# A new order of instructions on every engine, with joint chains of moments, in a linear-attention transformer kernel

## The edit

- A step of the eight now has one joint call of `moments` for the second norm of the step before and the first norm of this one (half 1), in which the instructions of both chains alternate; each chain keeps its waits. In all the orders, joint calls stand where two norms are taken up together; `hidden_moments` goes into the same function.
- The orders of PE, DVE and ACT are new in every step; the repeated body begins at t = 3 instead of 2, and steps 1 and 2 have orders of their own. The tables that say which PSUM tile is used are new.
- Half 0 of the input is loaded in two DMAs issued from ACT's queue, no longer from SyncE's behind the weights, and its high part is made in two instructions; the first product waits for the first of them only.
- The exp and ln table is loaded at ACT's start. In step 7, `exp_tables` is called once instead of three times.
- POOL no longer makes the high and low parts of halves 2 and 3: ACT makes the high ones, DVE the low ones. POOL instead does the last `with_constant` that DVE did; DVE does one `shifted` that POOL did.
- The last steps end with half 3 of the tokens where they ended with half 2.

The work is the same apart from the loads named above. The core of the diff:

```diff
-            load_x(0)
+
             load_x(1)
...
         def first_high(eng, p):
             n, q = p // 2, p % 2
             c = cols(n, q)
+            if p == 0:
+
+                eng.wait_ge(half_loaded, 16)
+                eng.tensor_copy(xh[:, 0:BANK], x[:, 0:BANK]).then_inc(b_ready, 1)
+                eng.wait_ge(x_loaded[p], 16)
+                eng.tensor_copy(xh[:, BANK:PAIR], x[:, BANK:PAIR]).then_inc(x_hi["2"][q], 1)
+                return
...
-            first_high(pool, 2)
-            first_low(pool, 2)
-            first_high(pool, 3)
-            first_low(pool, 3)
             shifted(pool, 1)
-            shifted(pool, 0)
+            with_constant(pool, 1)
             shifted(pool, 2)
+            shifted(pool, 3)
             with_constant(pool, 0)
-            with_constant(pool, 1)
-            shifted(pool, 3)
             with_constant(pool, 2)
+            with_constant(pool, 3)
...
+            act.dma_start(x[:, 0:BANK], x_in[:, 0:BANK]).then_inc(half_loaded, 16)
+            act.dma_start(x[:, BANK:PAIR], x_in[:, BANK:PAIR]).then_inc(x_loaded[0], 16)
+            exp_tables()
             act.wait_ge(vec_in, 16)
             act.wait_ge(b_ready, 2)
             key_neg(0, 0)
-            exp_tables()
             key_exp(0, 0)
+            query_neg(0, 1)
+            query_exp(0, 1)
+            first_high_of(2)
             key_neg(0, 1)
             key_exp(0, 1)
+            first_high_of(3)
             query_neg(0, 0)
-            query_neg(0, 1)
-            query_exp(0, 1)
             query_exp(0, 0)
-            key_neg(1, 1)
+            key_neg(1, 0)
+            key_exp(1, 0)
             share_log(0, 1)
-            key_exp(1, 1)
             share(0, 1)
             share_log(0, 0)
+            share(0, 0)
             gelu_once(0, 1)
             gelu_twice(0, 1)
+            gelu_once(0, 0)
+            gelu_twice(0, 0)
...
+
+            for t in range(3, STEPS - 1):
                 key_neg(t, 1)
                 exp_tables()
                 key_exp(t, 1)
                 key_neg(t, 0)
                 key_exp(t, 0)
+                query_neg(t, 0)
+                query_exp(t, 0)
                 query_neg(t, 1)
                 query_exp(t, 1)
-                query_neg(t, 0)
-                query_exp(t, 0)
+                share_log(t, 0)
+                share(t, 0)
                 share_log(t, 1)
                 share(t, 1)
-                share_log(t, 0)
-                share(t, 0)
                 gelu_down(t, 1)
                 gelu_once(t, 1)
                 gelu_twice(t, 1)
+                gelu_up(t - 1, 0, 0)
                 gelu_once(t, 0)
+                gelu_up(t - 1, 0, 1)
                 gelu_twice(t, 0)
-                gelu_up(t - 1, 0, 0)
-                gelu_up(t - 1, 0, 1)
                 gelu_up(t - 1, 0, 2)
                 gelu_up(t - 1, 0, 3)
+                rows("1", t, 1, 1)
+                rows("1", t, 1, 0)
                 rows("2", t, 1, 0)
                 rows("2", t, 1, 1)
-                rows("1", t, 1, 1)
-                rows("1", t, 1, 0)
                 gelu_down(t, 0)
                 whole("1", t, 1)
-                rows("1", t, 0, 0)
+                whole("2", t, 1)
                 high("2", t, 1)
-                whole("2", t, 1)
                 whole("1", t, 0)
                 gelu_up(t, 1, 0)
                 gelu_up(t, 1, 1)
                 gelu_up(t, 1, 2)
-                rows("2", t, 0, 1)
+                rows("2", t, 0, 0)
                 gelu_up(t, 1, 3)
...
             key_neg(7, 1)
             exp_tables()
             key_exp(7, 1)
+            query_neg(7, 1)
+            query_exp(7, 1)
             key_neg(7, 0)
             key_exp(7, 0)
-            gelu_up(6, 0, 0)
             query_neg(7, 0)
-            exp_tables()
             query_exp(7, 0)
-            query_neg(7, 1)
-            query_exp(7, 1)
+            share_log(7, 1)
+            share(7, 1)
             share_log(7, 0)
             share(7, 0)
             gelu_down(7, 1)
+            gelu_once(7, 1)
+            gelu_twice(7, 1)
+            gelu_up(6, 0, 0)
             gelu_once(7, 0)
             gelu_twice(7, 0)
             gelu_up(6, 0, 1)
             gelu_up(6, 0, 2)
             gelu_up(6, 0, 3)
-            exp_tables()
-            share_log(7, 1)
-            share(7, 1)
...
+            def moments(*norms):
+                work_of = {n: norm_work(*n) for n in norms}
+                for n in norms:
+                    k, t, p = n[:3]
+                    done, base, (rstd, shift, m, v, a, b) = work_of[n]
+                    if k == "g":
...
+                    else:
+                        even, odd, even2, odd2 = (stats[k][:, home(k, t, p), :, c] for c in (1, 4, 2, 5))
+                        dve.wait_ge(stats_ready[k][p], call_of(k, t) + 1)
+                        dve.tensor_tensor(a, even, odd, ALU.subtract).then_inc(done, 1)
+                        dve.tensor_tensor(b, even2, odd2, ALU.add).then_inc(done, 1)
+                        dve.tensor_tensor(m, even, odd, ALU.add).then_inc(done, 1)
+                        work_of[n] = done, base + 3, (rstd, shift, m, v, a, b)
+                for n in norms:
+                    done, base, (rstd, shift, m, v, a, b) = work_of[n]
+                    if n[0] == "g":
+                        dve.wait_ge(done, base)
+                        dve.scalar_tensor_tensor(a, m, -1.0, m, ALU.mult, ALU.mult).then_inc(done, 1)
+                    else:
+                        dve.wait_ge(done, base - 2)
+                        dve.scalar_tensor_tensor(a, a, P / 4.0, a, ALU.mult, ALU.mult).then_inc(done, 1)
+                for n in norms:
+                    done, base, (rstd, shift, m, v, a, b) = work_of[n]
+                    dve.wait_ge(done, base + 1)
+                    if n[0] == "g":
+                        dve.tensor_tensor(v, a, b, ALU.add).then_inc(done, 1)
+                    else:
+                        eps = BLOCK_EPS if n[0] in "12" else OUTER_EPS
+                        dve.scalar_tensor_tensor(v, b, P * eps, a, ALU.add, ALU.add).then_inc(done, 1)
+                rsqrt_of([(w[0], w[1] + 2, w[2], 1.0 if n[0] == "g" else float(P) ** 0.5) for n, w in work_of.items()])
+                for n in norms:
+                    done, base, (rstd, shift, m, v, a, b) = work_of[n]
+                    dve.wait_ge(done, base + 10)
+                    if n[0] != "g":
+                        dve.scalar_tensor_tensor(shift, m, -0.5, rstd, ALU.mult, ALU.mult).then_inc(done, 1)
+            def rsqrt_of(values):
+                for done, base, (out, shift, m, v, f, r), scale in values:
+                    dve.wait_ge(done, base)
+                    dve.tensor_scalar(r.bitcast(I32), v.bitcast(I32), -0.5, float(0x5F3759DF), ALU.mult,
+                                      ALU.add).then_inc(done, 1)
+                for done, base, (out, shift, m, v, f, r), scale in values:
+                    dve.wait_ge(done, base + 1)
+                    dve.tensor_tensor(f, r, r, ALU.mult).then_inc(done, 1)
+                for done, base, (out, shift, m, v, f, r), scale in values:
+                    dve.wait_ge(done, base + 2)
+                    dve.scalar_tensor_tensor(f, f, -0.5 * (0.375 * scale) ** 0.2, v, ALU.mult, ALU.mult).then_inc(done, 1)
...
+            for t in range(3, STEPS - 1):
                 keys(t, 1)
                 values(t, 1)
                 keys(t, 0)
                 values(t, 0)
-                query_round(t, 1)
                 fold_kv(t)
-                queries(t, 1)
                 query_round(t, 0)
                 queries(t, 0)
-                constant_part(t)
+                query_round(t, 1)
+                queries(t, 1)
+                low("1", t - 1, 0)
                 if t % 2 == 1:
                     take_attention(t // 2 + 1)
-                low("1", t - 1, 0)
+                constant_part(t)
                 second_sum(t, 1)
                 first_sum(t, 1)
                 row_stats("2", t, 1)
+                row_stats("1", t, 1)
                 first_sum(t, 0)
-                moments("2", t, 1)
-                row_stats("1", t, 1)
-                moments("1", t, 1)
+                moments(("2", t, 1), ("1", t, 1))
                 row_stats("1", t, 0)
-                moments("1", t, 0)
+                if t % 2 == 0:
+                    take_up(t // 2)
+                moments(("1", t, 0))
                 rows("1", t, 0, 1)
+                rows("1", t, 0, 0)
                 second_sum(t, 0)
                 high("1", t, 1)
-                if t % 2 == 0:
-                    take_up(t // 2)
                 low("1", t, 1)
                 row_stats("2", t, 0)
-                moments("2", t, 0)
+                moments(("2", t, 0))
                 low("2", t, 1)
-                rows("2", t, 0, 0)
+                rows("2", t, 0, 1)
                 high("1", t, 0)
```

(298 more changed lines are left out.)

358 lines of the change are left out of this document (151 added, 207 removed), and 29 rows, old and new, of tables (LAST_SLOTS, SECOND_SLOTS, SLOTS, TAIL_SLOTS).

## What the kernel has to compute

```python
for i in range(4):
    q, k, v = x @ Wq[i] + bq[i], x @ Wk[i] + bk[i], x @ Wv[i] + bv[i]
    Q, K = elu(q) + 1.0, elu(k) + 1.0
    KV = einsum('nsh,nsh->nh', K, v);  Ksum = sum(K, axis=1)      # over the 2048 tokens of a batch
    Z = 1.0 / (Q * Ksum[:, None, :] + 1e-06)
    a = gelu(gelu((Q * KV[:, None, :] * Z) @ Wo[i] + bo[i]))
    x = _ln(a + x, ln1_s[i], ln1_b[i])
    h = gelu(x @ W1[i] + b1[i])                                    # 128 -> 512
    x = _ln(gelu(h @ W2[i] + b2[i]) + x, ln2_s[i], ln2_b[i])
x = layernorm(x_input + x)
h = gelu_exact(x @ ternary(W_fc).T)                                # 128 -> 512
x = layernorm(x + layernorm(h, ln_w, ln_b) @ ternary(W_proj).T)
```

## Baseline

| | us |
|---|---|
| median of three runs (lowest, highest) | 502.14 (500.6, 503.85) |
| profiled execution: its time, its span | 501.86, 500.1 |
| PE busy | 449.2 (90%) |
| DVE busy | 406.9 (81%) |
| ACT busy | 398.1 (80%) |
| POOL busy | 21.0 (4%) |
| mean granted TensorE clock, share of full speed | 0.976 |

### Profiler output for the unedited kernel

One profiled execution on the slowest core, in us unless ns is written; L12 is line 12 of the kernel. 1 busy time (PEld: TensorE's weight loads), 2 busy tenths in 40 slices (PEclk: granted clock), 3 DMA queues, 4 the chain that ended last, 5 costly groups with the idle time before them and its releaser, 6 DMA issues.

```text
span 500.1 us, 6588 instructions
## 1 busy us (share of the span) xinstructions
PE 449.2 (90%) x2074; PEld 310.8 (62%) x2074; DVE 406.9 (81%) x1378; ACT 398.1 (80%) x554; POOL 21.0 (4%) x23
## 2 busy tenths in 40 slices
PE   7587998999899989998999899989999979989990
PEld 6455565656565656466646665666557547879890
DVE  5887879877996898689978986997689997956586
ACT  2877898979888988889898989898996657739271
POOL 2400000000000000000000000000002040100000
PEclk9988999999999999999999999999999998989995
DMA  8100000000010000001000000000002101001012
GB/s 279 59 2 0 0 23 1 1 0 1 2 41 2 22 0 1 1 1 42 1 1 0 1 0 2 0 1 1 0 10 76 32 11 43 1 1 43 2 49 78
DMA packets 5217, 10.40 MB, mean 21 GB/s; under 512 B 832, under 2 KB 1856, under 8 KB 5184
## 3 DMA queue, kind: packets, MB, share of 16 engines
q1 hardware_dynamic: 5184, 9.99, 5.9%
HBM read 7.90 MB, written 2.10 MB: 20 GB/s over the span
## 4 chain that ended last, share of the span: by engine, by line
PE 65%; DVE 21%; ACT 10%; issue 3%; DMA 1%; SPq 0%; ACTq 0%; DVEq 0%
PE tile L1112 17%; PE tile L1090 9%; PE tile L1086 9%; PE tile L1131 8%; PE tile L1087 8%; PE tile L1125 5%; PE tile L1202 5%; PE tile L1191 2%; DVE xl L702 2%; DVE nt L680 2%; ACT aa L365 2%; ACT nt L380 2%; ACT x L394 2%; DVE x L690 1%; DVE stats L673 1%
## 5 line engine op out<-in xcount | busy, mean ns | idle before, releaser
L1112 PE MATMUL tile<-h,w 128*128 128x512 f32 x256 | 113.2, 593 | 0.1
L1086 PE MATMUL tile<-xh,wh 128*128 128x512 f32 x224 | 96.5, 431 | 14.0 <-DVE xh L696 4.3
L1087 PE MATMUL tile<-xh,wl 128*128 128x512 f32 x224 | 88.7, 396 | 0.0
L1112 PEld LDWEIGHTS tile<-h,w 128*128 128x128 f32 x256 | 47.6, 190 | 53.3 <-issue 52.4
L372 ACT ACTIVATE h<-tile,vec 128x1024 f32<-128x1024 f32 x64 | 69.2, 1117 | 9.8 <-PE tile L1090 9.4
L380 ACT ACTIVATE nt<-tile,work 128x128 f32<-128x128 f32 x176 | 65.0, 467 | 15.1 <-DVE work L667 15.1
L1090 PE MATMUL tile<-xl,wh 128*128 128x512 f32 x224 | 72.3, 404 | 0.4
L1086 PEld LDWEIGHTS tile<-xh,wh 128*128 128x128 f32 x224 | 42.0, 188 | 37.1 <-issue 10.7
L673 DVE BATCH_NORM_STATS2 stats<-tile 128x6 f32<-128x128 f32 x256 | 53.5, 280 | 1.9 <-PE tile L1131 1.9
L1131 PE MATMUL tile<-ident,nt 128*128 128x128 f32 x288 | 40.7, 284 | 11.7 <-DVE nt L680 9.9
L1090 PEld LDWEIGHTS tile<-xl,wh 128*128 128x128 f32 x224 | 41.3, 189 | 14.3 <-DVE xl L702 4.2
(11 more groups left out here) (176 smaller groups left out, 698.2 us busy)
## 6 DMA issues: line engine op xcount, KB each, us to landing
x<-x_t SPq DMA_DIRECT2D x8, 512.0 KB, 5.3
out_r<-x SPq DMA_DIRECT2D x8, 256.0 KB, 2.1
raw_u<-layers SPq DMA_DIRECT2D x4, 256.0 KB, 2.7
w<-layers SPq DMA_DIRECT2D x4, 256.0 KB, 3.0
raw_a<-layers SPq DMA_DIRECT2D x4, 192.0 KB, 2.4
wo<-layers SPq DMA_DIRECT2D x4, 64.0 KB, 4.1
fc<-fc_t SPq DMA_DIRECT2D x1, 256.0 KB, 5.8
proj<-proj_t SPq DMA_DIRECT2D x1, 256.0 KB, 5.7
```

What stands on the lines that cost most here:

```text
L1086: pe.matmul(dst, wh[:, w0:w0 + P], xh[:, part(n, p, at)], start=True, stop=False)
L1087: pe.matmul(dst, wl[:, w0:w0 + P], xh[:, part(n, p, at)], start=False, stop=False)
L1112: mm = pe.matmul(dst, w2[:, (t - 1) // 2 % 2, j * P:(j + 1) * P], h[:, p, j * PAIR + at:j * PAIR + at + BANK], start=(j == 0), stop=(j == ...
```

## A guess before measuring

PE was taken to bound the repeated steps (busy 47.53 of 50 us), with looser ends. Terms: 502 - 2.6 - 3 - 3 - 1.5 + 1, about 493 us; predicted 493.5 us, range 487 to 502 us.

## Measured

The edit saved 0.9% of the run time.

| | before | after |
|---|---|---|
| median, us (lowest, highest; runs) | 502.24 (500.6, 505.7; 8) | 498.39 (496.25, 499.39; 8) |
| span of the profiled execution, us | 500.1 | 494.5 |
| PE busy, us | 449.2 | 446.0 |
| DVE busy, us | 406.9 | 405.1 |
| ACT busy, us | 398.1 | 379.6 |

The ratio of after to before is 0.991, with a 95% interval of 0.9886 to 0.9935: the change is about 4.5 us faster. That is clear of the noise, but only about half of what was forecast.

The account below looks back on a forecast made before the run.

Parts of the forecast that it names:

- the outcome held most likely: Whole kernel: faster by over 1%, chance 0.72, against 0.18 for within 1% and 0.10 for slower by over 1%.
- two table loads of 1.28 us off the chain: Opening chain: loading the table at ACT's start takes both loads, at 9.22 and 11.65 us, off; 2.6 us gained.
- the early input: Opening: issuing the 4.71 us input DMA from another queue and beginning on its first half brings 1 us.
- the new orders: Opening: new orders of the first two steps, where PE idles most, bring another 2 us.
- POOL's work: Early in the kernel: POOL's work lands on ACT and DVE and gives back 1 us.
- The joint chain: Six steps: second norm's links run in the first's gaps, saving about 2 us of DVE each; 3 us in all.
- the dropped returns to the exp table: Step 7: two returns dropped, four loads of 1.28 us; ACT has slack there, so 1.5 us gained.
- a close that keeps its serial chain of moments: End of the kernel: the close keeps its serial chain of moments; no gain counted.
- The strongest way to be slower: Repeated steps: PE newly waits for ACT or DVE, 1.5 us in each of five; about 508 us.

## Looking back

### Why the prediction was half right

The forecast was 493.5 us, 8.5 us faster; the kernel took 498.39 us, about 4.5 us faster by the ratio. The direction was right and the time lay within the stated range of 487 to 502 us, but the gain was half of the forecast. It is a gain of 0.9%, so the outcome held most likely, faster by over 1%, did not come about by this figure. The terms of the forecast add up to 492.9 us; where the last 0.6 us came from is not said in it.

**The main cause of the measured outcome.** The traces divide by the exp table loads that open steps 2 and 7. The opening ahead of them won 3.9 us (97.44 to 93.56 us), steps 2 to 6 won 4.1 us (241.7 to 237.6 us), and step 7 with the tail lost 2.4 us (160.9 to 163.3 us). That is 5.6 us between the two profiled executions, and 4.5 us by the ratio of all. The gain stayed small because of one stop in step 7: SyncE reloads the input of half 1 only behind the wait of half 0's reload, and the new DVE order needs it at once. PE stood still for 6.5 us and then ran at half clock for 5.6 us. With these two reloads exchanged, and nothing else, the kernel took 490.4 us, ratio 0.9743 to the kernel before: 8.4 us less, and the wait was gone.

**The opening: right in its sum and in its largest term.** Forecast: two table loads of 1.28 us off the chain (2.6 us), 1 us from the early input, 2 us from the new orders, 1 us back for POOL's work, together 4.6 us. Measured: 3.9 us in the traces, and 5.3 us by ratio with the opening of the kernel before put back alone (503.7 us); executions with the same opening differ by some 1.5 us there (93.56 and 95.04 us to the load of step 2). The tables alone were worth 3.1 us: with the first load put back behind ACT's first Relu, which brings both loads back, the kernel took 501.4 us. The early input was probably worth less than 1 us: the first product began at 6.80 us instead of 7.22 us in the profiled executions, and between 6.48 and 7.41 us in others with the same input loads. In the kernel after it did not wait for the input: the first half was rounded by 6.1 us, but PE was at its 22 starting products of `ones` until 6.79 us, which took 5.06 us where they took 4.34 us before. The weights and biases shared the DMA with the input and came later (first use of the biases at 4.54 us instead of 3.31 us), and the first products ran at 0.43 us each; the cause of that is open. The input, the new orders and POOL's rounding were not run one by one, so their three terms are not confirmed. The Trainium skill, "ScalarE: Activation LUTs", What ACT_TABLE_LOAD costs, gives some 1283 ns for the load itself; the trace agrees, with 1.28 us for every one of its loads.

**The joint chain: near the right size by luck, for the wrong reason.** Forecast: 3 us in all, as about 2 us of DVE would go from each of six steps, DVE was not the bound, and PE had waited 9.9 us in all for rows scaled by DVE. The repeated steps did win 4.1 us in five steps. But the joint chain is not a small gain of its own that adds to the order's. With it taken apart in the new order the kernel took 518.4 us, 20 us more; with it alone put into the old order, 513.6 us, 11 us more than before. Of the four kernels that these make, only the one with both is faster than the kernel before: the new order runs 17 us of a step through DVE alone, so that 2.0 us more of DVE there became 2.0 us more of waiting on PE and cost 1.5 us more behind it, by 3.1 us at a granted clock of 0.51, and in the old order the joint chain gave the second norm's results 3.7 us later to ACT, which waited 3.9 us for them. The forecast priced chain and order as a sum of independent terms. What counted was which engine the chain of waits ran through at that place, PE before and DVE after (over the whole span PE has 65% of the chain before and 33% after, DVE 21% and 41%). Whether the new order could bear separate chains that stand elsewhere in it was not run.

**Step 7 and the close: the step that failed.** Forecast: 1.5 us gained from the dropped returns to the exp table, and a close that keeps its serial chain of moments. The returns did go, and ACT's busy time fell by 18.5 us over the span (398.1 to 379.6, of which 6.4 us are five table loads fewer), yet the stretch became 2.4 us longer. That is 3.9 us of error against the forecast, the greater part of the 4.9 us by which the median missed it. With the step and the tail put back into the old orders the kernel took 496.4 us, 2.3 us less. The size of the gain was wrong too: with the two reloads exchanged, the stretch took 153.9 us, 7.0 us less than before, and that was not divided between the dropped loads and the new orders. The strongest way to be slower had been named: PE made to wait for a DVE result that it did not wait for before. It was looked for in the repeated steps, and came once, in step 7, from SyncE's order of loads, which the change left alone there. The close did not stay as it was either. The last stretch of the chain of waits, which is DVE's but for short pieces, grew from 13 us (487.1 us to the end) to 22 us (472.4 us to the end), with the moments and sums of two halves and the last rows in it. PE still worked beside it and ended its last product at 480.8 us, 13.7 us before the end, where it was 13.0 us. From the load of the last table to the end the kernel is 2.0 us shorter (500.1 - 413.62 = 86.5 us, then 494.5 - 410.02 = 84.5 us).

### What to carry to other kernels

When one engine's order is changed, check the orders that were left alone as well, the load queue above all: a load whose own data are free can stand behind the wait of another, and nothing shows it until its reader moves up. Price a change of latency at the place where its result is read, by the chain of waits there, not by the engine's mean idle time: the same 2 us of DVE cost 3.6 us a step when they came back in one order, and taking them out, with one result later for it, cost 2.0 us a step in the other. And count an idle gap of PE together with the stretch at half clock behind it.

### What the runs showed of the hardware

- Small DVE instructions (128 x 8) that depend on each other start 0.20 us apart; two independent chains, alternated, advance by one link each in the same 0.20 us. The joint chain of two norms took 2.7 us where two apart took 4.7 us (213.78 us to 216.44 us in the kernel after, 225.26 us to 229.94 us in the kernel with the chains apart).
- A PE wait of 2.4 us, with one of 0.6 us close behind it, was followed by 3.1 us at a granted clock of 0.51, and one of 6.5 us by 5.6 us at 0.50; waits of 0.9 us and less in the repeated steps of the kernel after left the clock at 1.00, and so did three waits of 3.2 us together, the longest 1.5 us, in a step of the old order with the joint chain.
- In the kernel before, DVE's 128 x 512 subtraction L716 took 1.41 us once and 0.69 us in its three other calls; at that time (10.56 to 11.97 us) POOL ran a cast of 128 x 1024 and began a subtraction of that size. In the kernel after, where POOL does neither, all four took 0.69 us. That POOL is the cause was read from this overlap alone.
